# Expert stage of a mixture-of-experts layer: where the gated product is kept

## What was changed

The multiply writes its product over the up product, in the same PSUM bank; the SBUF buffer `hid` is gone. ScalarE's copy to h_hi and VectorE's subtraction to h_lo read the bank. The bank is so held longer: TensorE's up product waits for h_lo of the expert that had it before, and no longer for the multiply, and the gate product waits for silu alone. VectorE's waits for the readers of the old `hid` are dropped. The copy of the shared stage is untouched but for the same wait at its start.

```diff
--- before.py
+++ after.py
@@ -239,7 +239,6 @@
         rows = xn
         token_now = sb2("token_now", [P, S], U32)
         silu = [work_b[q][:, 0:512] for q in range(2)]
-        hid = [work_b[q][:, 512:1024] for q in range(2)]
         h_hi = sb2("h_hi", [P, SH, 512], F32R)
         h_lo = sb2("h_lo", [P, SH, 512], F32R)
         y_out = x_in
@@ -670,7 +669,7 @@
                         act.wait_ge(w2_loaded[q], 16 * (i + 1))
                         act.activation(w2_hi[q][:], w2_raw[q], ACT.Copy).then_inc(w2_hi_done[q], 1)
                         act.wait_ge(hid_done[q], i + 1)
-                        act.activation(h_hi[q][:, 0], hid[q], ACT.Copy).then_inc(h_hi_done[q], 1)
+                        act.activation(h_hi[q][:, 0], psGU[q][1][:], ACT.Copy).then_inc(h_hi_done[q], 1)
                     if c:
                         i, q = c
                         act.wait_ge(y_done[q], 2 * i + 1)
@@ -834,9 +833,7 @@
                         i, q = bb
                         dve.wait_ge(silu_done[q], i + 1)
                         dve.wait_ge(u_done[q], i + 1)
-                        wait_reuse(dve, h_hi_done[q], i, 1)
-                        wait_reuse(dve, h_lo_done[q], i, 1)
-                        dve.tensor_tensor(hid[q], silu[q], psGU[q][1][:], ALU.mult).then_inc(hid_done[q], 1)
+                        dve.tensor_tensor(psGU[q][1][:], silu[q], psGU[q][1][:], ALU.mult).then_inc(hid_done[q], 1)
                     if a:
                         i, q = a
                         dve.wait_ge(w13_hi_done[q], i + 1)
@@ -849,7 +846,7 @@
                         dve.tensor_tensor(w2_lo[q][:], w2_raw[q], w2_hi[q][:].bitcast(F32), ALU.subtract)\
                             .then_inc(w2_lo_done[q], 1)
                         dve.wait_ge(h_hi_done[q], i + 1)
-                        dve.tensor_tensor(h_lo[q][:, 0], hid[q], h_hi[q][:, 0].bitcast(F32), ALU.subtract)\
+                        dve.tensor_tensor(h_lo[q][:, 0], psGU[q][1][:], h_hi[q][:, 0].bitcast(F32), ALU.subtract)\
                             .then_inc(h_lo_done[q], 1)
                     if c:
                         i, q = c
@@ -1000,9 +997,8 @@
                         pe.wait_ge(w13_lo_done[q], i + 1)
                         pe.wait_ge(rT_hi_done[q], C * (i + 1))
                         pe.wait_ge(rT_lo_done[q], C * (i + 1))
-                        wait_reuse(pe, silu_done[q], i, 1)
-                        wait_reuse(pe, hid_done[q], i, 1)
-                        for k, done in enumerate((g_done, u_done)):
+                        for k, (free, done) in enumerate(((silu_done, g_done), (h_lo_done, u_done))):
+                            wait_reuse(pe, free[q], i, 1)
                             three_passes(pe, psGU[q][k][:], [
                                 ((w13_hi[q][:, k, ch], w13_lo[q][:, k, ch]), (xT_hi[q][:, ch], xT_lo[q][:, ch]))
                                 for ch in range(C)]).then_inc(done[q], 1)
@@ -1055,7 +1051,7 @@
 
                 pe.wait_ge(sw_lo_done, 2)
                 for q in range(2):
-                    pe.wait_ge(hid_done[q], E // 2)
+                    pe.wait_ge(h_lo_done[q], E // 2)
                     pe.wait_ge(rT_hi_done[q], C * (E // 2))
                     pe.wait_ge(rT_lo_done[q], C * (E // 2))
                     pe.wait_ge(y_act[q], E // 2)
```

## The program it belongs to

```python
# x: (128, 128, 256), adj: (128, 128)
x = x + gnn(layernorm(x), adj, adj, b)
# then the layer with experts, on xf = layernorm(x) as 16384 rows of 256:
E, K, CAP = 64, 2, 512
scores = sigmoid(xf @ gate_w.T)
top_scores, top_idx = top_k(scores, K)        # normalised, times 2.5
# each expert takes its first 512 rows into buf[e]
h = silu(einsum('ecd,edh->ech', buf, w1)) * einsum('ecd,edh->ech', buf, w3)
y = einsum('ech,ehd->ecd', h, w2)             # (64, 512, 256)
routed = sum over K of y at (expert, position) * score
shared = silu(xf @ sw1) * (xf @ sw3) @ sw2
x = x + shared + routed
```

## Where the time went without the edit

| what | value |
|---|---|
| three runs | 963.67, 966.21, 974.93 us; median 966.21 us |
| the profiled execution | 967.21 us, span 965.5 us, mean granted clock 0.972 |
| busy over the span | PE 856.5, VectorE (DVE) 767.7, GpSimd (POOL) 723.5, ScalarE (ACT) 612.6 us |
| expert stage | first and last `hid` multiply start at 262.3 and 604.9 us |
| PE busy in 300 to 400, 400 to 500, 500 to 600 us | 98.77, 95.75, 96.41 us, granted clock 1.00 |
| one gather call of GpSimd, 430 to 440 us | 0.94 to 0.95 us in six places, 1.27 at 433.94 us and 1.22 at 438.02 us |
| wait of `h_hi` for the multiply, 270 to 600 us | 46.8 us, 60 times |

### One profiled run, no edit

One profiled execution on the slowest core, in us unless ns is written; L12 is line 12 of the kernel. 1 busy time (PEld: TensorE's weight loads), 2 busy tenths in 40 slices (PEclk: granted clock), 3 DMA queues, 4 the chain that ended last, 5 costly groups with the idle time before them and its releaser, 6 DMA issues.

```text
span 965.5 us, 20205 instructions
## 1 busy us (share of the span) xinstructions
PE 856.5 (89%) x4793; PEld 688.4 (71%) x4809; DVE 767.7 (80%) x1900; ACT 612.6 (63%) x1734; POOL 723.5 (75%) x917
## 2 busy tenths in 40 slices
PE   5887887776499999999999989899999989999975
PEld 5555555553388888888888878688777868778764
DVE  3999999997567777777777767498899868887865
ACT  5888889985466676666667666455455535544542
POOL 4999999996677777677777674477777577777574
PEclk9999999998699999999999999999999989999988
DMA  6666666763378888778888876879999879999975
GB/s 199 227 224 223 233 238 220 245 230 117 100 243 270 272 268 262 261 249 266 271 276 268 270 240 217 308 246 306 287 326 306 274 256 304 314 307 306 292 239 169
DMA packets 156085, 244.49 MB, mean 253 GB/s; under 512 B 16096, under 2 KB 123040, under 8 KB 156064
## 3 DMA queue, kind: packets, MB, share of 16 engines
q1 hardware_dynamic: 131488, 177.11, 54.0%
q0 software_dynamic: 24576, 67.14, 23.9%
HBM read 160.30 MB, written 83.89 MB: 253 GB/s over the span
## 4 chain that ended last, share of the span: by engine, by line
POOL 33%; PE 28%; issue 19%; DMA 9%; ACT 7%; DVE 2%; POOLq 0%; SPq 0%; ACTq 0%; DVEq 0%
POOL work_a L565 21%; PE bank L274 19%; PE bank L995 6%; POOL xn L549 4%; ACT pos_junk L599 3%; DMA xn<-xn_rows,token_now 3%; POOL posdot L492 3%; DMA xn_columns<-work_b 2%; ACT xn L618 2%; DMA work_a<-slot_rows,slot_now 2%; POOL norm L505 1%; POOL seen L519 1%; PE bank L945 1%; POOL tagged L531 1%; POOL mask L515 1%
## 5 line engine op out<-in xcount | busy, mean ns | idle before, releaser
L565 POOL DMA_INDIRECT work_a<-slot_rows,slot_now x256 | 251.5, 982 | 111.1 <-issue 87.9
L549 POOL DMA_INDIRECT xn<-xn_rows,token_now x248 | 255.2, 1029 | 82.7 <-issue 78.2
L716 ACT ACTIVATE work_a<-work_a,neigh,tok_now 128x256 f32<-128x256 f32 x128 | 66.6, 590 | 90.5 <-DMA work_a<-slot_rows,slot_now 89.1
L761 DVE TENSOR_SCALAR work_a<-slot_iota,rec 128x512 bf16<-128x512 f16 x256 | 105.4, 472 | 10.2 <-ACT pos_junk L599 10.0
L839 DVE TENSOR_TENSOR work_b<-work_b,bank 128x512 f32<-128x512 f32 x64 | 44.1, 688 | 82.7 <-PE bank L274 45.0
L274 PE MATMUL bank<-xT_hi,w_hi 128*128 128x512 f32 x256 | 106.8, 417 | 0.5 <-issue 0.5
L274 PE MATMUL bank<-xT_hi,sw_hi 128*128 128x512 f32 x256 | 101.5, 396 | 3.0 <-DVE xT_lo L869 3.0
L274 PE MATMUL bank<-xT_hi,w_lo 128*128 128x512 f32 x256 | 100.9, 394 | 0.0
L274 PE MATMUL bank<-xT_lo,sw_hi 128*128 128x512 f32 x256 | 100.5, 392 | 0.0
L274 PE MATMUL bank<-xT_hi,sw_lo 128*128 128x512 f32 x256 | 100.4, 392 | 0.0
L274 PE MATMUL bank<-xT_lo,w_hi 128*128 128x512 f32 x256 | 99.9, 390 | 0.0
(11 more groups left out here) (123 smaller groups left out, 2367.8 us busy)
## 6 DMA issues: line engine op xcount, KB each, us to landing
slot_rows<-x_in SPq DMA_DIRECT2D x64, 512.0 KB, 4.2
work_a<-in_L_ffn_w_dram SPq DMA_DIRECT2D x192, 128.0 KB, 2.8
x_in<-in_x_dram SPq DMA_DIRECT2D x32, 512.0 KB, 3.8
xn_rows<-xn SPq DMA_DIRECT2D x32, 512.0 KB, 4.6
xn_columns<-work_b SPq DMA_DIRECT2D x32, 512.0 KB, 5.3
xn<-xn_columns SPq DMA_DIRECT2D x32, 512.0 KB, 5.8
work_a<-xn_rows SPq DMA_DIRECT2D x32, 512.0 KB, 7.7
res<-in_x_dram SPq DMA_DIRECT2D x32, 512.0 KB, 7.2
```

The source lines that it names most:

```text
L549: pool.indirect_dma_start(out=rows[q][:, s, :], out_offset=None, in_=xn_dram, in_offset=bass.IndirectOffsetOnAxis(ap=now[:, s:s + 1], axis ...
L565: pool.indirect_dma_start(out=pair_rows[q][:, k, :], out_offset=None, in_=y_dram, in_offset=bass.IndirectOffsetOnAxis(ap=slot_now[q][:, k: ...
L716: act.activation(pair_rows[q][:, TOPK * t, :], pair_rows[q][:, TOPK * t, :], ACT.Identity, bias=neigh[q][:, t:t + 1], scale=tok_now[q][:, ...
L761: dve.tensor_scalar(at_pos[q][:, k, :], slot_iota[:], rec[q][:, k:k + 1], None, ALU.is_equal)\
```

## A guess before measuring

The prediction took TensorE to bound the expert stage, GpSimd's gathers close behind. ScalarE's and VectorE's savings and TensorE's waits counted nothing, shorter gather calls 3 us: 966.2 - 3 = 963 us, range 956 to 970.

## Timing with the edit

The kernel now needs 0.87% less time.

| | before | after |
|---|---|---|
| median | 966.21 us | 956.68 us |
| lowest to highest of 7 runs | 958.13 to 974.93 us | 950.23 to 960.80 us |
| profiled execution / span | 967.21 / 965.5 us | 954.0 / 952.3 us |
| first to last multiply of the expert stage (start times) | 262.3 to 604.9 us | 262.3 to 595.3 us |

The ratio after to before is 0.9913, 95% interval 0.9883 to 0.9942: 0.9% faster, clear of noise. The time lies in the predicted range, 0.7 us above its lower end; the gain is 9.5 us where 3 were forecast.

What follows compares the result with a forecast made beforehand.

Steps and rivals of the forecast that it cites:

- ScalarE's copy to fall from 632 to 599 ns: Expert stage, copy reading PSUM: ScalarE gains 33 ns per expert, but idles for TensorE before silu, so is not the limit.
- TensorE's later wait: Expert stage, up product waits for the residual of the expert two before: 5 us of slack, sum on TensorE 0.
- The loss of 80 ns per expert between gate and up products: Expert stage, slower side: residual's wait stops TensorE loading weights ahead; 64 x 0.08 = 5 us, 971 us; held unlikely.
- the long calls beside two-SBUF-input subtractions: Expert stage, GpSimd's gather calls: 1.22 to 1.27 us beside such VectorE subtractions, 0.94 us in most places.
- that term: GpSimd's gather calls, one of three two-SBUF-input subtractions removed: 0.13 us per expert, 8 us over the stage, about 3 at the end.
- TensorE as the limit at 5.3 us per expert: Expert stage: TensorE works without a gap between two experts, one per 5.3 us, with GpSimd's row gathers close behind.
- a 10 us wait for rows: TensorE before the transposes, 270 to 600 us: 10.2 of 10.8 us idle waits for gathered rows; about a third won, 3 us.

## Looking back

### Why the prediction was right on direction and range, and wrong on the limiting engine and the size of the gain

**The main cause.** The gain comes from one operand: VectorE's subtraction of the high part reads the product from PSUM and no longer both its inputs from SBUF. A gather call of GpSimd that starts while VectorE runs an instruction with two SBUF inputs takes 1.25 to 1.31 us on average and not 0.95. Before, 63 of the 256 gather calls of the expert stage were long; after, 10 (on both sides three of them beside the routing stage's last instructions). The calls together fell from 263.8 to 244.6 us, and the stage from 342.6 to 333.0. With the change kept and only that operand put back into SBUF (read from silu's buffer, which ScalarE's silu then waits for) the kernel took 964.8 us, ratio 1.0004 (0.9967 to 1.0041) to the kernel before; with only that operand (and the wait that guards its bank) moved to PSUM in the old kernel, 956.2 us, ratio 0.9893 (0.9829 to 0.9957), against 956.7 for the whole change. The operand is both needed and enough.

The Trainium skill, page "SBUF — State Buffer", section "Who interferes with whom", says that a VectorE instruction with two SBUF inputs contends with a GpSimd instruction that reads SBUF, and one with at most one SBUF input, outside its two-port modes, does not. This case's traces agree: 23 of 23 calls that start beside the old subtraction are long, 0 of 53 beside the new one. The same section infers that `tensor_tensor` leaves the generation of DMA descriptors alone, since that needs the write side; the measurement decides here: the call that issues an indirect DMA is lengthened by 0.3 us on average. Which part of the call is held up, its reading of the row numbers or its making of descriptors, no run separates.

**Right: no engine's work of its own gets shorter in a way that counts.** The prediction took ScalarE's copy to fall from 632 to 599 ns (598 measured) and to be worth nothing at the end. With the copy at 598 ns and the operand in SBUF there was no gain, and with the copy at 633 ns and the operand in PSUM there was all of it.

**Right: TensorE's later wait costs nothing.** The up product waits for the subtraction of two experts before, which had ended 5 us ahead. With three gather calls per expert in place of four (the last 128 rows left out) TensorE sets the pace, and the kernel with this wait and the one without both take 322.9 us for the stage. The loss of 80 ns per expert between gate and up products, which the prediction named as the way to the slower side, would have made 5 us and did not show.

**Right: GpSimd is the way to a gain.** The prediction named the long calls beside two-SBUF-input subtractions and the operand that would leave them.

**Too small: the size of that term.** It was put at 0.13 us per expert by share of time (one such instruction of three taken away). It was 0.30 us per expert (19.2 us over 64). For the collisions with the changed instruction itself the estimate was good: 23 calls, each 0.36 us longer than the usual 0.946, make 8.3 us, 0.13 per expert. What the prediction left out is that the others go too: beside the weights' subtractions and at the end of the multiply 37 calls were long before and 7 are after, which makes the other 11 us. The timelines suggest why: before, the three instructions follow each other for 1.6 us, longer than the 1.25 us from one call to the next, so one call in four always starts among them. After, the stretch is 1.03 us, and the calls settle on both its sides. That the schedule settles there is seen in both kernels that have the operand in PSUM; that it must is argued, not shown.

**Wrong: which engine bounds the stage.** The prediction had TensorE as the limit at 5.3 us per expert, with about a third of a 10 us wait for rows to be won. But the 5.3 us that it read was GpSimd's: three calls of 0.95 and one of 1.22 us with a gap of 0.30 each give 5.27 us. TensorE's own pace, measured with three gather calls per expert and so with GpSimd out of the way, is 5.15 us, and 322.9 us for the stage; the whole kernel took 944.6 us from the kernel before and 943.7 from the changed one. TensorE only looked gapless at 5.3. The timeline of the kernel before shows it, at the change from down product to transposes of two experts in turn (start us, duration us):

```profile
433.03 0.28 PE L274 MATMUL bank<-w_hi,h_lo 128*128 128x256 f32 x1
433.05 1.04 PEld L995 LDWEIGHTS bank<-ident,xn 128*128 128x128 f32 x8
...
438.17 0.28 PE L274 MATMUL bank<-w_hi,h_lo 128*128 128x256 f32 x1
...
438.37 1.03 PEld L995 LDWEIGHTS bank<-ident,xn 128*128 128x128 f32 x8
```

The first time the transposes' weights follow the last matmul's start by 0.02 us, the second time by 0.20. That wait of 0.18 us is the difference between 5.32 us, from one expert's transposes to the next here, and TensorE's 5.15. It does not show as idle time of the matmuls, because the matmul's record is 0.28 us long, though such matmuls start every 0.12 us. The weight loads of the transposes show more of it, in a row that the prediction did not use (270 to 600 us, before and after):

```profile
L995 PEld LDWEIGHTS bank<-ident,xn 128*128 128x128 f32 x480 | 62.1, 208 | 17.0 <-issue 14.8 <-DMA xn<-xn_rows,token_now 0.6
```

```profile
L992 PEld LDWEIGHTS bank<-ident,xn 128*128 128x128 f32 x480 | 62.7, 208 | 8.0 <-issue 7.8
```

Added up over the stage, from the second expert on, the first of these loads starts 19.9 us late before the change and 8.6 us after, taking 0.02 us behind the last matmul as on time; with three gather calls it is never late. So 19.7 us (342.6 - 322.9) could be won and not 10, and the change won 9.6. The median from multiply to multiply fell from 5.34 us to TensorE's 5.15.

**Right by a small margin: the range.** The two errors pull the same way, and 956.7 us lies only 0.7 us above the range's lower end of 956. That the range held is in part luck.

**Where the rest went.** GpSimd saved 19.2 us and the stage 9.6: four calls now take 5.0 us with their gaps, less than TensorE's 5.15, so past that point a faster GpSimd only waits. The stage stays 10.1 us above TensorE's pace. Eight of its 63 intervals are over 5.25 us, the longest 9.01 and 7.15, and together they are 9.8 us above 8 x 5.15; the two longest follow two pauses of GpSimd's issue, 3.54 and 3.75 us, which the kernel before has too (3.55 and 3.49 us). They come ahead of calls 114 and 226 in every kernel measured with four gather calls. With three there is one of 1.46 us ahead of call 114, and no call 226; it delays no transposes. The combination's gathers pause at the same two calls in all kernels (2.2 to 6.0 us). So the pause goes by the count of calls and not by the stage; what it is stays open.

### What to carry to other kernels

Where GpSimd issues gathers, look at what VectorE does at the moment a call starts, and put one input of its `tensor_tensor` in PSUM where the data already passes through it: the instruction itself gets no faster, but the calls do. A stage in which two engines look full has its limit found by unloading one of them; the pace that is left is the other's. How many calls collide depends on the length of the contended stretch against the spacing of the calls, not only on its share of the time: below the spacing, calls can miss it altogether.

### What the hardware showed that was not expected

A gather call is held up only by what runs at its start, and only until that one instruction is over. Its start is what counts: the call at 437.78 us of the kernel after overlaps a two-SBUF-input subtraction from 437.94 us on and still takes 0.95 us, while the call that starts at 438.02 us of the kernel before, inside such a subtraction, takes 1.22. The hold ends early too: that call starts 0.32 us before VectorE's next instruction (438.34 us) and is 0.27 us longer than usual, although two more subtractions with both inputs in SBUF follow. The same holds for all 128 long calls of the expert stage, over the kernels measured here, that have a VectorE instruction following at once: each is longer than 0.946 us by the time from its start to the next VectorE instruction, less 0.03 to 0.05 us.

VectorE never paid for the collision: its subtraction to h_lo took 682 to 685 ns on average in every kernel, with both inputs in SBUF or one in PSUM.
